# Placing the projection rows behind every second unit of a quarter in a two-convolution kernel

### Which function is being tuned?

```python
x = lax.conv_general_dilated(x, w_in, (1, 1), 'SAME', dimension_numbers=DN)      # 64 -> 256
x = x + b_in[None, :, None, None]
xp = x.reshape(B, C, H // P, P, W // P, P).transpose(0, 1, 2, 4, 3, 5)
xf = jnp.fft.rfft2(xp) * fft_filter                                              # 8x8 blocks
xp = jnp.fft.irfft2(xf, s=(P, P))
x = xp.transpose(0, 1, 2, 4, 3, 5).reshape(B, C, H, W)
x = lax.conv_general_dilated(x, w_dw, (1, 1), 'SAME', dimension_numbers=DN, feature_group_count=C)
x = x + b_dw[None, :, None, None]
x = jax.nn.gelu(x, approximate=False)
x = lax.conv_general_dilated(x, w_out, (1, 1), 'SAME', dimension_numbers=DN)     # 256 -> 64
return x + b_out[None, :, None, None]
```

### What was edited?

The eight rows of a quarter stood behind units 4 to 11. Now they stand behind units 1, 3, 5, 7, 9, 11, 12 and 14, and VectorE's order of turns and row additions follows them. The work itself, the stores (`STORE_AT`), the loads and the waits are the same.

```diff
-    ROW_AT = 4
-    ORDER = {0: "aa", 1: "aa", 2: "aa", 3: "a", 4: "ra", 5: "ra", 6: "r", 7: "r", 8: "rb", 9: "rb", 10: "rb", 11: "rb",
-             12: "bb", 13: "bb", 14: "b", 15: ""}
+    ROWS_AT = (1, 3, 5, 7, 9, 11, 12, 14)
+    ORDER = {0: "aa", 1: "ra", 2: "a", 3: "ra", 4: "a", 5: "ra", 6: "a", 7: "ra", 8: "bb", 9: "rb", 10: "b", 11: "rb",
+             12: "rb", 13: "b", 14: "rb", 15: "b"}
     STORE_AT = 8
...
-                        if 0 <= u - ROW_AT < NJ and not (first and q == 0):
-                            out_row(i, q, u - ROW_AT)
+                        if u in ROWS_AT and not (first and q == 0):
+                            out_row(i, q, ROWS_AT.index(u))
```

### Where does the old version spend its time?

How to read it: one execution, slowest core, us unless ns; L and a number is a source line. 1 busy time by engine, 2 the same in 40 slices (tenths; PEclk the granted TensorE clock), 3 DMA queues, 4 the chain that set the end, 5 groups by cost and what they waited for, 6 DMA issues and landing times.

```text
span 2910.1 us, 80912 instructions
## 1 busy us (share of the span) xinstructions
PE 2714.6 (93%) x34900; PEld 2184.1 (75%) x34900; DVE 1700.6 (58%) x1810; ACT 1567.1 (54%) x3308; POOL 645.0 (22%) x657
## 2 busy tenths in 40 slices
PE   8989697699999996999999999999999999999996
PEld 6489597677777775887787787787787787777773
DVE  7222125535646444576676676676676676767665
ACT  0412122255555553776576576576676666666662
POOL 0000001024444444223122122122122222222220
PEclk9999897699999998999999999999999999999996
DMA  2399982037777688655866866766766766757763
GB/s 52 130 336 252 221 239 76 14 161 304 300 322 300 294 340 349 213 184 178 280 190 189 274 194 198 253 197 199 254 194 212 242 196 217 242 182 234 230 187 137
DMA packets 560613, 637.72 MB, mean 219 GB/s; under 512 B 14071, under 2 KB 473570, under 8 KB 541282
## 3 DMA queue, kind: packets, MB, share of 16 engines
q1 hardware_dynamic: 559662, 629.19, 64.5%
q0 software_dynamic: 608, 3.48, 0.5%
HBM read 380.70 MB, written 251.92 MB: 217 GB/s over the span
## 4 chain that ended last, share of the span: by engine, by line
PE 55%; DMA 3%; SPq 1%; DVE 1%; issue 0%; POOL 0%; ACT 0%; DVEq 0%; ACTq 0%; POOLq 0%
PE z_ps L981 30%; PE z_ps L983 13%; PE out_ps L960 12%; DMA op<-op_scratch 3%; SPq L921 0%; DVE zt L1069 0%; DVE image L1087 0%; POOL xsh L1016 0%; SPq L918 0%; SPq L928 0%; ACT zs L1037 0%; PE out_ps L996 0%; DVEq L880 0%; ACT mid L1046 0%; ACTq L880 0%
## 5 line engine op out<-in xcount | busy, mean ns | idle before, releaser
L981 PE MATMUL z_ps<-xsh,op 128*64 128x180 f32 x8192 | 1341.8, 320 | 61.4 <-POOL xsh L1016 60.8
L981 PEld LDWEIGHTS z_ps<-xsh,op 128*64 128x64 f32 x8192 | 1092.1, 136 | 263.3 <-issue 200.5
L983 PE MATMUL z_ps<-xs,op 128*64 128x160 f32 x8192 | 1262.2, 313 | 0.0
L1037 ACT ACTIVATE zs<-z_ps,bdw_all 128x198 f32<-128x198 f32 x2048 | 757.9, 423 | 514.8 <-PE z_ps L983 507.6
L983 PEld LDWEIGHTS z_ps<-xs,op 128*64 128x64 f32 x8192 | 899.4, 136 | 0.5
L1069 DVE STREAM_TRANSPOSE zt<-zs 128x704 f32<-128x704 f32 x576 | 803.7, 1448 | 64.3 <-ACT zs L1037 38.4
L1016 POOL COPY xsh<-xs 64x640 f32<-64x640 f32 x512 | 364.3, 715 | 1318.0 <-PE z_ps L983 967.6
L1087 DVE TENSOR_TENSOR image<-out_ps,image 128x704 f32<-128x704 f32 (+1 forms) x384 | 298.7, 820 | 336.7 <-PE out_ps L960 336.7
L1014 ACT COPY xsh<-xs 64x640 f32<-64x640 f32 x512 | 371.4, 726 | 82.4 <-DMA op<-op_scratch 70.2
L960 PE MATMUL out_ps<-zt,wout_at 32*64 32x352 f32 x8192 | 378.1, 477 | 22.4 <-DVE image L1087 18.8
L828 DVE TENSOR_TENSOR coef_st<-c_ps,bias_f 128x512 f32<-128x512 f32 x360 | 239.8, 689 | 265.0 <-PE c_ps L766 253.4
(11 more groups left out here) (89 smaller groups left out, 1311.6 us busy)
## 6 DMA issues: line engine op xcount, KB each, us to landing
coef_scratch<-coef_st SPq DMA_DIRECT2D x40, 4096.0 KB, 13.0
xs<-coef_scratch SPq DMA_DIRECT2D x256, 640.0 KB, 4.8
op<-op_scratch SPq DMA_DIRECT2D x256, 512.0 KB, 5.8
padded<-in_x SPq DMA_DIRECT2D x128, 512.0 KB, 5.6
out<-image SPq DMA_DIRECT2D x64, 1024.0 KB, 9.3
op_scratch<-region SPq DMA_DIRECT2D x16, 512.0 KB, 8.0
region<-in_w SPq DMA_DIRECT2D x1, 6400.0 KB, 38.4
region<-in_taps POOLq DMA_DIRECT2D x4, 784.0 KB, 7.7
```

Of the source, the lines that this page charges most:

```text
L981: nc.tensor.matmul(tile[0:PF, :, ts, :], op[k][:, side, at, :], xsh[unit % SR][:, :, :, c], start=side == 0, stop=side == 1, skip_group_ch ...
L983: mm = nc.tensor.matmul(tile[PF:128, :, ts, 0:NJ], op[k][:, side, at, :], xs[k][:, :, :, at], start=side == 0, stop=side == 1, skip_group_ ...
L1037: nc.scalar.activation(zs[u // (UNITS // 2)][:, (u * CB + c) % 32, :], z_ps[bank % 4][:, c % 2 * NCOL:(c % 2 + 1) * NCOL], ACT.Gelu, bias= ...
```

### What were the times without the change?

| what | before |
|---|---|
| median of 3 runs | 2916.17 us (2914.69 to 2916.90) |
| profiled execution, its own time | 2911.96 us |
| span of the profile | 2910.1 us |
| TensorE busy | 2714.6 us, 93% |
| VectorE busy | 1700.6 us, 58% |
| ScalarE busy | 1567.1 us, 54% |
| unit matmuls, L981 and L983 | 8192 of 320 ns and 8192 of 313 ns |
| row matmuls, L960 | 8192, 378.1 us busy |
| one turn, L1069 | 576 of 1448 ns |
| TensorE idle ahead of L981, ended by L1016 | 60.8 us |

### Faster or slower?

The kernel now needs 0.88% less time.

The changed kernel takes 2890.8 us (median of 4 runs, 2888.13 to 2892.80) against 2916.53 us for the kernel before (median of 4); the ratio is 0.9912, 95% interval 0.9895 to 0.9929. That is 25.7 us, or 0.9%, less.

The account below looks back on a forecast made before the run. TensorE was taken to bound the stage, except in quarter 0 with stores; there 8.3 us extra become about 4 in seven pairs, 28 us less, for a forecast of 2888 us, range 2874 to 2908.

Parts of the forecast that it names:

- TensorE sets the pace, and the rows cost the same wherever they stand: Whole stage: a quarter without waits takes 51.9 us, a bare unit 2.49 us, a row 1.51 us; moving rows changes none.
- The transfers stay, and 3 us more work stand ahead of the late load: From unit 8 of quarter 0 to unit 4 of the next: six rows instead of four, 39 us instead of 36.
- The size, 4 us in each of seven pairs: Quarter 0 with stores: its extra 8.3 us become about 4, in seven pairs, so 28 us less.
- Unit 4 still waits about 3 us for its load, and row 1 about 2 us in the shadow of that: Quarter 1: the late load holds unit 4 back about 3 us; the last stores delay row 1 some 2 us, hidden.
- In the other quarters row 0 is wanted 0.3 us after its turns end: Start of other quarters: two VectorE "a" turns of 1.45 us end 0.3 us before row 0 is wanted.
- the way to a slower kernel, 2934 us: Margin missed: TensorE waits 1.5 us at row 0 in 31 quarters, 46 us less 28; slower by over 0.2%, chance 0.10.
- The clock falls less: Stretch behind the stores: TensorE's clock, 0.97 in quarter 0, falls less after the change; no time given for it.

### Why was the prediction right?

**The cause, outright.** The kernel became 25.7 us faster because two more projection rows now stand in quarter 1 ahead of unit 4, whose load lands late behind the stores of quarter 0 (one of the two also stands ahead of unit 2, whose load is late as well). Moving the rows in quarter 1 alone gained 25.7 us (ratio 0.9910); moving them in quarters 0, 2 and 3 alone gave a ratio of 1.0001; and with the stores of seven pairs left out the old and the new order took 2862.8 and 2865.1 us, so there was nothing left to gain. In the profiled executions the quarters 0 and 1 of the seven pairs with stores took 50.6 us more than quarters without stores before and 27.4 us more after, 23.2 us less. This is the extra time of the table. It is made up of what TensorE waits for late loads, what it waits at row 1 of quarter 1 for a turn (VectorE's transpose, which stands behind the addition of row 0, and this behind the stores), and the stretches at half clock behind such waits (about 1.7 us each, from a mean clock of 0.79 over 8 us):

| us, seven pairs | waits for loads | waits for turns | clock at half | sum | extra time read |
|---|---|---|---|---|---|
| before | 36.9 | 0 | 7 x 1.7 = 11.9 | 48.8 | 50.6 |
| after | 6.7 | 13.3 | 4 x 1.7 = 6.8 | 26.8 | 27.4 |
| rows moved in quarter 1 alone | 8.4 | 14.2 | 3 x 1.7 = 5.1 | 27.7 | 28.6 |
| after, a semaphore for each store | 18.0 | 0 | 1 x 1.7 = 1.7 | 19.7 | 20.3 |

The two spans differ by 19.2 us: the 23.2 us, less 2.9 us by which the stage begins later in the trace after (its first unit matmul stands at 1159.8 against 1156.9 us, outside the change), less 1.1 us in the rest, 0.8 of them behind the start of the last quarter.

**TensorE sets the pace, and the rows cost the same wherever they stand.** Right: an undisturbed quarter takes 51.9 us before and after, and with no stores every quarter from the second pair on but the last does in both orders.

**The transfers stay, and 3 us more work stand ahead of the late load.** Right. In the pair that the prediction was worked out from, the copies that wait for this load start 67.6 us after quarter 0 starts before and 66.6 us after; unit 4 itself starts 68.4 and 68.1 us after it, on average over the seven pairs. Within nearly the same time TensorE now has two rows more done, 3.0 us of work, and this is most of the 3.3 us that a pair gained. The DMA engines are full for 32 us in a row, at 383 to 387 GB/s. The Trainium skill, "HBM Reference", section "Specifications (TRN2)", gives about 425 GB/s for a core that streams alone, bounded by its 16 DMA engines; this stretch stays below that with its DMA share at 1.03, so the share, and not the GB/s, told that it was full.

**The size, 4 us in each of seven pairs.** The term was a little too large. That one pair gave 4.0 us, but its extra time of 8.3 us was nearly the largest; the seven average 7.2 before and 3.9 after, so the gain is 3.3 each, 23.2 us in the profiles instead of 28. Of the 3.3, 2.4 are shorter waits and 0.7 are the clock. One pair was taken for seven.

**Unit 4 still waits about 3 us for its load, and row 1 about 2 us in the shadow of that.** The 2 us of row 1 were right (13.3 us in seven pairs), the rest the wrong way round. The wait for the row comes first, and the late load of unit 4 hides in it: unit 4 does not wait at all, and the load waits that are left, 6.7 us in seven pairs, stand at unit 2. That the sum came out all the same owes something to luck, as the two waits stand in for each other: with a semaphore for each store the row's wait was gone, unit 4 waited about 2 us again, the load waits rose from 6.7 to 18.0 us, and the median stayed, 2890.66 against 2890.8 us.

**In the other quarters row 0 is wanted 0.3 us after its turns end.** Right, and missing this margin was the way to a slower kernel, 2934 us. The timeline after, at the start of quarter 2:

```profile
1889.25 5.53 DVE L1069 STREAM_TRANSPOSE zt<-zs 128x704 f32<-128x704 f32 x4
...
1895.08 1.44 PE L960 MATMUL out_ps<-zt,wout_at 32*64 32x352 f32 x32
```

The turns end at 1894.78 and the row starts at 1895.08, with no wait, and the quarter takes 51.9 us.

**The clock falls less.** Right in its direction; the prediction gave it no price of its own: the half clock (1.2 instead of 2.4 GHz) follows the waits in all seven pairs before and in four after, 5.1 us less. In the pair that the prediction was worked out from it fell both times, so the 4.0 us there are shorter waits almost alone. Which pairs it strikes is not explained: after waits of 2.6 us in all it fell in the second pair with stores, after 3.0 us it did not in the fifth. The Trainium skill, "TensorE: Matmul & The Clock Gate", Part 1, says that activity releases a throttle which is on by default; the trace agrees in that the clock fell only behind stretches in which TensorE idled, and never in this part of the stage without stores.

### What carries over to other kernels?

When transfers come in a burst and a load lands late behind them, count the compute work that stands between the request for that load and its use. Work that can be placed anywhere is worth most there: here 3 us of rows brought 3.3 us in each of seven pairs, the clock's share included, and the same move in three other quarters brought nothing. Placing more work between the burst's start and the request was not tried here. Before you remove a wait, look for the one that it hides; and average over all repeats of a stretch before you multiply one of them.

### What did the runs show of the hardware?

- Issuing a transfer took longer when the queue was behind. In the changed kernel, issuing the load of 512 KB took SyncE 0.66 us at 1806.95, ahead of the stores, and 6.69 us at 1835.36, with stores and loads under way. What stood behind it on SyncE came late: the next load was issued at 1842.10, though the buffer that it needs, that of units 0 and 1 of quarter 1, was free from about 1838.8 (an estimate: the quarter's start at 1833.8 and two units of 2.49 us).

```profile
1806.95 0.66 SPq L921 DMA_DIRECT2D op<-op_scratch  x1
...
1835.36 6.69 SPq L921 DMA_DIRECT2D op<-op_scratch  x1
```

- Moving the use of the late load changed the waits (30.2 us less for loads in seven pairs) while the transfers stayed nearly as they were: from the issue of that load to the first copy that waits for it, 14.2 us passed before and 13.7 us after, and a store took 9.3 and 9.7 us (medians) from issue to landing.
